# First stage of an attention and FFN kernel: the residual's copy, the weights' layout, the order of the projections and the hand-over to attention are changed

**Trace summary.** The page is one execution under the profiler, slowest core; times in us unless marked ns, Lnnn a source line. Parts: engine busy times, 40 slices in busy tenths (PEclk is TensorE's granted clock), DMA queues, the critical chain, the costliest instruction groups (busy, mean ns, idle before and its releaser), DMA issues.

```text
span 1514.8 us, 25870 instructions; the slowest of 8 cores (1504.0 to 1514.8 us)
## 1 busy us (share of the span) xinstructions
PE 1304.6 (86%) x6976; PEld 602.8 (40%) x6976; DVE 1120.1 (74%) x1605; ACT 906.5 (60%) x1124; POOL 77.3 (5%) x111
## 2 busy tenths in 40 slices
PE   1499995999998999999999888899899699889964
PEld 0244442444444444444444333344344244334422
DVE  2366743778888888888888776748899799979950
ACT  1143333898888888888988895444445345345410
POOL 2000000000000000000000000110000000000000
PEclk9999997999999999999999999999999799999977
DMA  9975625143424342523324443785556366554633
GB/s 189 230 223 171 200 92 94 30 82 67 82 54 82 54 81 54 95 54 81 68 44 82 85 151 85 132 160 153 136 170 174 112 186 169 163 143 144 163 90 77
DMA packets 109929, 178.07 MB, mean 118 GB/s; under 512 B 44848, under 2 KB 56112, under 8 KB 106960
## 3 DMA queue, kind: packets, MB, share of 16 engines
q1 hardware_dynamic: 93840, 127.85, 30.5%
q0 software_dynamic: 15952, 48.57, 18.7%
HBM read 156.52 MB, written 50.59 MB: 137 GB/s over the span
## 4 chain that ended last, share of the span: by engine, by line
PE 50%; DVE 15%; issue 13%; ACT 11%; DMA 9%; DVEq 1%; ACTq 0%; SPq 0%; POOL 0%; POOLq 0%
PE pss L538 11%; PE ps L628 10%; PE ps L599 10%; ACT eb L696 9%; PE psv L554 8%; DMA out<-xtile 6%; PE ps L614 3%; DVE m L828 2%; PE psp L486 2%; DVE FT L912 2%; DVE FT L911 2%; DVE FT L908 2%; DMA xtile<-x 2%; PE psp L498 1%; PE psk L518 1%
## 5 line engine op out<-in xcount | busy, mean ns | idle before, releaser
L696 ACT ACTIVATE eb<-pss 128x1024 bf16<-128x1024 f32 (+3 forms) x640 | 551.6, 897 | 89.5 <-PE pss L538 52.9
L538 PE MATMUL pss<-qh,k 112*128 112x512 bf16 (+3 forms) x1280 | 355.7, 347 | 50.4 <-ACT eb L696 35.5
L828 DVE TENSOR_TENSOR m<-m,eb 128x1024 bf16<-128x1024 bf16 (+2 forms) x528 | 312.7, 592 | 86.3 <-ACT eb L696 64.6
L554 PE MATMUL psv<-eb,v 128*128 128x512 bf16 (+3 forms) x1280 | 340.8, 347 | 0.2 <-ACT eb L696 0.2
L628 PE MATMUL ps<-W2C,HQ 128*128 128x512 bf16 x1024 | 246.2, 396 | 44.9 <-DVE HQ L916 41.7
L599 PE MATMUL ps<-xg,W1C 128*128 128x512 bf16 x1024 | 235.4, 384 | 0.0
L710 ACT ACTIVATE FT<-ps,b1t 128x512 f32<-128x512 f32 x128 | 86.8, 687 | 215.7 <-PE ps L599 164.7
L538 PEld LDWEIGHTS pss<-qh,k 112*128 112x128 bf16 x1280 | 109.2, 97 | 234.4 <-issue 191.8
L628 PEld LDWEIGHTS ps<-W2C,HQ 128*128 128x128 bf16 x1024 | 102.2, 101 | 179.2 <-issue 68.6
L554 PEld LDWEIGHTS psv<-eb,v 128*128 128x128 bf16 x1280 | 116.8, 97 | 88.5 <-issue 3.5
L599 PEld LDWEIGHTS ps<-xg,W1C 128*128 128x128 bf16 x1024 | 101.6, 99 | 125.2 <-issue 8.1
(11 more groups left out here) (84 smaller groups left out, 1239.6 us busy)
## 6 DMA issues: line engine op xcount, KB each, us to landing
W1C<-w1bf SPq DMA_DIRECT2D x128, 256.0 KB, 3.8
W2C<-w2bf SPq DMA_DIRECT2D x128, 256.0 KB, 2.9
xtile<-x SPq DMA_DIRECT2D x32, 512.0 KB, 5.7
out<-xtile SPq DMA_DIRECT2D x16, 512.0 KB, 6.0
k<-kst SPq DMA_DIRECT2D x16, 512.0 KB, 6.6
r<-rd SPq DMA_DIRECT2D x16, 512.0 KB, 4.9
w1bf<-w POOLq DMA_DIRECT2D x16, 512.0 KB, 5.6
w2bf<-w POOLq DMA_DIRECT2D x16, 512.0 KB, 5.6
```

What stands on the lines that cost most here:

```text
L538: ins = e.matmul(PSS[:, x.u % 2, c, 0:x.w], K[0:112, kt, key:key + 128], QH[0:112, x.h % 2, x.g * 512 + x.off:x.g * 512 + 512], start=True ...
L554: ins = e.matmul(PSV[:, x.grp % 2, x.off:512], VT[:, (x.h // 2) % 2, x.chunk + 16 * c, at:at + 128], EB[:, x.u % EBN, c, 0:x.w], start=(x. ...
L696: e.activation(EB[:, u % EBN, :, 0:x.w], PSS[:, u % 2, :, 0:x.w], AF.Exp, scale=SCALE96).then_inc(s_sex, 1)
L828: ins = e.tensor_tensor(m[:, :, x.off:512], m[:, :, x.off:512], eb, ALU.max)
```

**Old kernel.**

| what | value |
|---|---|
| median of 3 runs | 1517.27 us (1516.53 to 1518.75) |
| profiled execution | 1516.31 us, span of its slowest core 1514.8 us |
| span of the eight cores | 1504.0 to 1514.8 us |
| busy share of the span | TensorE 86%, VectorE 74%, ScalarE 60%, GpSimd 5% |
| TensorE busy in 0 to 20, 20 to 40, 40 to 60 us | 0.00, 3.89, 2.16 us |
| DMA share in the same | 0.99, 1.07, 1.06 |
| TensorE busy in 220 to 240, 240 to 260 us | 16.71, 8.17 us |
| DMA share in the same | 0.03, 1.03 |

**Computes.**

```python
# x: (4, 4096, 1024); H = 16 heads, DH = 64, DR = 32 rotary dims, DKV = 256
xn = layernorm(x)
q   = concat(heads(xn @ Wq), rope(heads(xn @ Wqr)))
lat = xn @ Wkvd
k   = concat(heads(lat @ Wku), rope(xn @ Wkr) for every head)
v   = heads(lat @ Wvu)
attn = causal softmax of (q k^T / sqrt(96)), with exp(lobo_log) in the denominator
out = x + (attn v) @ Wo + ffn(xn)      # ffn: 1024 -> 4096 -> 1024, piecewise-linear gelu
```

**Modification.**

- The residual isn't stored from xtile any more; 16 copies of 512 KB go from x to out, DRAM to DRAM, on GpSimd's queue during attention, alternating with the conversions of W2, and the conversions come at shorter steps (each 12 units, not 16).
- Wq, Wqr, Wkr and Wkvd are laid out by the host so that a partition's part is one long run; Wqr and Wq come in four pieces each with a semaphore each. The order of the queue is keys first, then both tables, then Wqr and Wq. Tables of odd blocks are loaded for 32 partitions only.
- In every block the key comes ahead of the latents; in the first round, latents of blocks 0 and 1 come ahead of the queries of block 0.
- The barrier is gone; each engine waits for what it needs. Buffers are placed in another order, so that K's early parts lie on buffers that are free early.
- The first K is evicted from PSUM to K directly, its halves by VectorE and ScalarE; the ones in V are written by GpSimd.

```diff
 def front_jobs():
...
+        own, other = ([Job("kr", G), Job("lat", G, 0), Job("lat", G, 1)] for G in (2 * k, 2 * k + 1))
+        queries = [Job("qr", 2 * k, m) for m in range(4)] + [Job("q", 2 * k, m) for m in range(8)]
+        if k == 0:
+            seq += own + [Job("T", i) for i in range(4, 8)] + other
+            ahead = [Job("T", i) for i in range(8, 12)]
+            for n, job in enumerate(queries):
+                seq.append(job)
+                if n in (4, 6, 8, 10):
+                    seq.append(ahead.pop(0))
+            continue
...
 def sync_prog(e):
...
                 e.wait_ge(s_xn, i - 3)
-                if (i // 4) % 2:
-                    e.wait_ge(s_xout[slot], 16 * (i // 8 + 1))
...
-            if (i // 4) % 2 == 0:
-                store(i)
...
-        barrier(e, 1)
-        for i in range(4):
-            e.dma_start(out=K[64:96, i, :], in_=kr_rp[:, :]).then_inc(s_krl, 16)
...
         load_q(0)
-        load_k(0)
+        load_q(1)
+        e.wait_ge(s_rope, last["kr"].rope)
+        e.wait_ge(s_xn, 32)
+        for i in range(4):
+            if i == 2:
+                e.wait_ge(s_pmm, last["q"].pmm)
+            e.dma_start(out=K[64:96, i, :], in_=kr_rp[:, :]).then_inc(s_krl[i], 16)
...
 def pe_prog(e):
-        e.wait_ge(s_wkv, 3 * 16)
+        e.wait_ge(s_idn, 16)
...
-                e.wait_ge(s_wqr, 32)
+                e.wait_ge(s_wqr[x.m], 16)
...
-        e.wait_ge(s_pmm, front[-1].pmm)
-        barrier(e, 1)
...
 def act_prog(e):
-        for n in range(1, 16, 2):
+        for n in (0, 1, 2, 3, 4, 5, 6, 7, 9, 11, 13, 15):
...
-                e.activation(KST[:, n * 512:(n + 1) * 512], bank, AF.Copy).then_inc(s_kea, 1)
+                e.activation(K[0:64, 1, n * 512:(n + 1) * 512], bank[64:128, :], AF.Copy).then_inc(s_kea, 1)
...
 def dve_prog(e):
-            e.memset(VT[:, b, :, 64:128], 1.0)
...
+            if n < 8:
+                e.tensor_copy(K[0:64, 0, i * 512:(i + 1) * 512], bank[0:64, :]).then_inc(s_kev, 1)
...
 def pool_prog(e):
-        for b in range(2):
-            e.dma_start(out=WQR[:, b, :, :], in_=by_row(wqrd[b])).then_inc(s_wqr, 16)
-        e.dma_start(out=WQ[:, :, :], in_=by_row(wqd)).then_inc(s_wq, 16)
         load_table(1)
+        for m in range(4):
+            e.dma_start(out=WQR[:, m, :, :, :].rearrange("p a b c -> p (a b c)"),
+                        in_=wqrd[m]).then_inc(s_wqr[m], 16)
+        for i in range(4):
+            e.dma_start(out=WQ[:, 2 * i:2 * i + 2, :, :].rearrange("p m b c -> p m (b c)"),
+                        in_=wqd[2 * i:2 * i + 2].rearrange("m p f -> p m f")).then_inc(s_wq[i], 16)
...
-        for i in range(36):
-            e.wait_ge(s_sex, 16 * (i + 1))
+        for i in range(52):
+            e.wait_ge(s_sex, 12 * (i + 1))
+            if i >= 20 and i % 2 == 0:
+                n = (i - 20) // 2
+                e.dma_start(out=outd[n * 128:(n + 1) * 128, :],
+                            in_=xd[n * 128:(n + 1) * 128, :]).then_inc(s_xout, 16)
+                continue
...
+        e.wait_ge(s_xout, 16 * 16)
```

More of the change, by code:

```diff
@@ L65, in front_jobs @@
     for k in range(4):
-        own = [Job("lat", 2 * k, 0), Job("lat", 2 * k, 1), Job("kr", 2 * k)]
-        own += [Job("qr", 2 * k, m) for m in range(4)] + [Job("q", 2 * k, m) for m in range(8)]
+        own, other = ([Job("kr", G), Job("lat", G, 0), Job("lat", G, 1)] for G in (2 * k, 2 * k + 1))
[8 more added lines that the diff above has]
+            continue
         ahead = [Job("T", 8 * k + 4 + i) for i in range(8 if k < 3 else 4)]
-        for n, job in enumerate(own):
+        for n, job in enumerate(own + queries):
             seq.append(job)
@@ L74, in front_jobs @@
         seq.extend(ahead)
-        seq += [Job("lat", 2 * k + 1, 0), Job("lat", 2 * k + 1, 1), Job("kr", 2 * k + 1)]
+        seq += other
     pmm = bank = eva = evd = rope = 0
@@ L155, in build_program @@
     xd = inp("x", [T, E])
[L156 to L159, removed]
+    wqd = inp("wq", [8, 128, 1024])
+    wqrd = inp("wqr", [4, 128, 2048])
+    wkrd = inp("wkr", [128, 512])
+    wkvdd = inp("wkvd", [128, 2048])
     wkud = inp("wku", [256, E])
@@ L195, in build_program @@
     s_cst, s_wat, s_w1f, s_w2f = sem("cst"), sem("wat"), sem("w1f"), sem("w2f")
-    s_xin, s_xout = [sem("xin%d" % i) for i in range(4)], [sem("xout%d" % i) for i in range(4)]
+    s_xin, s_xout = [sem("xin%d" % i) for i in range(4)], sem("xout")
     s_xnd, s_tbl = [sem("xndA"), sem("xndB")], [sem("tblA"), sem("tblB")]
-    s_wkv, s_wqr, s_wq = sem("wkv"), sem("wqr"), sem("wq")
+    s_idn, s_wkv, s_one = sem("idn"), sem("wkv"), sem("one")
+    s_wqr, s_wq = [sem("wqr%d" % i) for i in range(4)], [sem("wq%d" % i) for i in range(4)]
     s_var, s_sd, s_xn, s_tr, s_tev = sem("var"), sem("sd"), sem("xn"), sem("tr"), sem("tev")
@@ L206, in build_program @@
     s_pmm, s_rope = sem("pmm"), sem("rope")
-    s_bar = sem("bar")
     s_hmm, s_hev, s_t2, s_fg = sem("hmm"), sem("hev"), sem("t2"), sem("fg")
@@ L212, in build_program @@
     s_smm, s_sex, s_max = sem("smm"), sem("sex"), sem("max")
-    s_row, s_qro = sem("row"), [sem("qroA"), sem("qroB")]
+    s_row, s_qro = [sem("row%d" % i) for i in range(4)], [sem("qroA"), sem("qroB")]
     s_mrg, s_tp, s_mx = sem("mrg"), sem("tp"), sem("mx")
     s_pv, s_ys, s_rc, s_yn = sem("pv"), sem("ys"), sem("rc"), sem("yn")
-    s_krl = sem("krl")
+    s_krl = [sem("krl%d" % i) for i in range(4)]
     s_kld, s_qh = [sem("kldA"), sem("kldB")], [sem("qhA"), sem("qhB")]
@@ L245, in build_program @@
     xtile = sb("xtile", [128, 4, E], F32)
+    WQ = sb("wq_sb", [128, 8, 8, 128], BF16)
+    WQR = sb("wqr_sb", [128, 4, 2, 8, 128], BF16)
+    SLAB = sb("slab", [128, 3, 8, 512], BF16)
     xn = sb("xn", [128, 4, E], BF16)
[L247 to L251, removed]
     TB = sb("tb", [128, 2, 2, 512], F32)
@@ L257, in build_program @@
     WKR = sb("wkr_sb", [128, 8, 64], BF16)
-    WQR = sb("wqr_sb", [128, 2, 8, 512], BF16)
-    WQ = sb("wq_sb", [128, 8, 1024], BF16)
+    st6 = sb("st6", [128, 4, 2, 6], F32)
+    mv = sb("mv", [128, 4, 2], F32)
+    sd = sb("sd", [128, 4, 2], F32)
+    epst = sb("epst", [128, 1], F32)
     leave(len(ctx) - a0)
@@ L265, in build_program @@
     KST = sb("kst", [128, T], BF16)
+    QH = sb("qh", [128, 2, 2048], BF16)
     VT = sb("v", [128, 2, 32, 192], BF16)
-    QH = sb("qh", [128, 2, 2048], BF16)
     EB = sb("eb", [128, EBN, 2, 512], BF16)
@@ L297, in vhz @@
         e.wait_ge(s_vh, vh_n[0])
-    def barrier(e, n):
-        e.sem_inc(s_bar, 1)
-        e.wait_ge(s_bar, 5 * n)
     front, bank_job = front_jobs()
@@ L306, in build_program, with latents @@
     last_unit = [max(x.u for x in units if x.h == h) for h in range(H)]
+    last = {kind: [x for x in front if x.kind == kind][-1] for kind in ("lat", "kr", "q", "qr")}
+    KV0 = 12
+    def latents(i):
+        G = 2 * i if i < 4 else 2 * (i - 4) + 1
+        return [x for x in front if x.kind == "lat" and x.G == G][-1].eva
     def kv_step(u):
@@ L354, in sync_prog @@
             e.wait_ge(s_xin[slot], 8 * 16)
-            e.wait_ge(s_xout[slot], 4 * 16)
         for b in range(2):
@@ L366, in load_q @@
                 e.wait_ge(s_smm, last_unit[h - 2] + 1)
+            elif h == 0:
+                e.wait_ge(s_pmm, last["qr"].pmm)
+                e.wait_ge(s_eva, last["q"].eva)
+                for b in range(2):
+                    e.wait_ge(s_qro[b], 8 * 16)
             e.dma_start(out=QH[0:64, h % 2, :],
@@ L372, in load_k @@
         def load_k(j):
-            e.wait_ge(s_kev, 16 * j if j else 4)
-            if j == 0:
-                e.wait_ge(s_kea, 4)
+            e.wait_ge(s_kev, KV0 + 16 * j - 8)
             if j >= 2:
@@ L423, in sync_prog @@
         load_q(0)
-        load_k(0)
+        load_q(1)
[5 more added lines that the diff above has]
+            e.dma_start(out=K[64:96, i, :], in_=kr_rp[:, :]).then_inc(s_krl[i], 16)
         for h in range(H):
-            if h + 1 < H:
+            if 0 < h < H - 1:
                 load_q(h + 1)
@@ L482, in pe_prog @@
             if x.kind == "qr":
-                e.wait_ge(s_wqr, 32)
+                e.wait_ge(s_wqr[x.m], 16)
                 for b in range(2):
                     for dc in range(8):
-                        ins = e.matmul(PSP[:, x.banks[b] % 6, :], WQR[:, b, dc, x.m * 128:(x.m + 1) * 128],
+                        ins = e.matmul(PSP[:, x.banks[b] % 6, :], WQR[:, x.m, b, dc, :],
                                        xT[:, dc, :], start=(dc == 0), stop=(dc == 7))
@@ L489, in pe_prog @@
                 continue
-            if x.kind == "q":
-                e.wait_ge(s_wq, 16)
+            e.wait_ge(*((s_wq[x.m // 2], 16) if x.kind == "q" else (s_wkv, 32)))
             bank = PSP[:, x.banks[0] % 6, :]
@@ L494, in pe_prog @@
                 if x.kind == "q":
-                    ins = e.matmul(bank, WQ[:, dc, x.m * 128:(x.m + 1) * 128], xT[:, dc, :],
+                    ins = e.matmul(bank, WQ[:, x.m, dc, :], xT[:, dc, :],
```

(113 more changed lines are left out.)

**Predicted.** Until the first score the kernel was taken as bound by transfers at both ends and TensorE between; 28 + 7 + 12 = 47 us and some 3 us for a less cold TensorE gave 50 us less: 1467 us, between 1456 and 1483.

**Outcome.** The edit saved 0.86% of the run time.

The changed kernel takes 1504.07 us (median of 6, 1502.14 to 1510.65); the kernel before takes 1518.36 us beside it. The ratio is 0.9914 (95% interval 0.9891 to 0.9937): faster by 13 to 14 us, where 50 us were forecast.

The account below looks back on a forecast made before the run.

Parts of the forecast that it names:

- Hand-over: From the last front matmul to the first score: 13 us in place of 24.6, since K copy and barrier go.
- First latents at 20 to 25 us: Start of the front: without the residual's stores, first latents at 20 to 25 us, block 1 behind them.
- Queries of block 0 from about 40 us, and queries and block 1 done near 74 us in place of 102: Early front: without stores, queries paced by weight pieces; block 0's queries and block 1's keys end 28 us sooner.
- 7 us of waits for the residual's stores in later blocks: Rest of the front, 133.3 us before: some 7 us of waits for stores of later blocks go too.
- 3 us for a TensorE that starts the attention less cold: Start of the attention: some 3 us gained because TensorE begins it less cold.
- Later stages keep their work, the residual copies run under the attention: Attention and after: work unchanged, the residual copies run under the attention; no term in the sum.
- The way to end slower: Copies and last weight conversions share one queue; output projection and FFN stall over 55 us: 1522 us; slower had chance 0.03.

**Why the prediction was wrong in size.**

The direction was right; the main cause of the 13 to 14 us is the hand-over to the attention. From the front's last projection to the first score it takes 10.5 us in place of 24.6 (median of the cores 24.8), while the front, of which most of the gain was expected, ends as late as before on the median core (232.4 us in place of 232.5). With K's copy by DMA put back alone, the hand-over took 15.3 us and the kernel 1515.89 us, level with the kernel before (ratio 0.9997, 0.998 to 1.0013). Of what was lost with it only 4.8 us lie in the hand-over itself; the attention behind it was 5.5 us longer on the slowest core, by a colder start (2 us) and a longer wait for softmax sums (12.9 us in place of 9.4), and the FFN 1.6 us.

x is loaded in row tiles of 128 tokens, x0 to x31, four to a block.

- **Hand-over: forecast 13 us in place of 24.6, since K's copy and the barrier go; measured 10.5.** The total was right, but partly by luck, since its split was not as thought: put back by itself, K's copy cost 4.8 us there, not the 11.27 us that it took in the old chain. The other 9.3 us fall to the rest of the hand-over: before, K's rotated rows, its mask rows and the queries were all issued behind the barrier, from 238.6 us on. These parts weren't tried singly.
- **First latents at 20 to 25 us: measured 41.91 us.** The key and latents of block 0 waited for x6 (read at 35.52 us), not for their own last tile x3 (15.59 us): ScalarE takes the square root for tile i+3 before it evicts the transposed tile i from PSUM. The forecast left this look-ahead of the programs out.
- **Queries of block 0 from about 40 us, and queries and block 1 done near 74 us in place of 102: the step that failed.** Measured: queries from 78.41 us, done at 108.0 us. Instead of 28 us gained, 6 us were lost. The change itself put the queries behind block 1; block 1, whose last tile is x7, hung on x10 by the same look-ahead; and x10, issued at 47.59 us, was there at 67.57 us, after 19.89 us in transfer beside weights. TensorE stood still 19.65 us for it. So the new order wanted four more tiles of x, x7 to x10, before the first query. With the old order of the first round (queries of block 0 ahead of block 1) put back into the changed kernel, the queries ran from 46.20 us, the front ended at 206.8 us in place of 232.3, and the kernel took 1480.89 us (ratio to before 0.9769, 0.9741 to 0.9796). So 22 to 23 us of the missing gain were in the kernel, and the order covered them up; the front then ended 28.5 us sooner than before the change, of 35 that the forecast had for it. Two other edits confirm the chain: with the loads of Wq, Wku and Wvu held back until x10 was there, x10 was read at 52.37 us and the kernel took 1493.34 us; with ScalarE's eviction and VectorE's normalisation put ahead of their look-ahead, block 1 started at 48.86 us and the kernel took 1497.47 us, less than hoped, since VectorE then stood waiting for x10 with the rotations of keys and queries behind it.
- **7 us of waits for the residual's stores in later blocks: measured 9.0 us** (133.3 to 124.3 us from the end of block 0's queries and block 1's keys to the front's). Right.
- **3 us for a TensorE that starts the attention less cold: right, but covered up.** In the first 10 us of the attention the granted clock was 1.00 in place of 0.65 on the slowest cores, and ScalarE was busy 8.35 us in place of 6.03. On the two cores that waited least for softmax sums the attention took 657.4 and 657.3 us, against 661.4 before.
- **Later stages keep their work, the residual copies run under the attention: the cost of that was put at nothing, and wrong.** On the slowest core the attention got 3.9 us longer. The copies, with the weight conversions beside them, lay next to the loads for the last stages: SyncE's issues of W1 and Wo took 30.9 us there in place of 13.8, the sums of head 14 came back behind them, and VectorE waited 9.4 us. With the copies moved to the middle of the attention and the conversions at their old pace, that wait was gone on every core and the attention took 657 to 660 us. Whether this brings time stays open: that kernel took 1518.67 and 1519.25 us, with 612 to 618 us for the FFN at a granted clock of 0.89 to 0.90 on six cores, but 594 and 599 us at 0.94 to 0.95 on two. With the old order besides it was level with the old order alone (ratios 0.9757 and 0.9769), on a chip whose second die was granted less with the kernel before too. What lowers the clock isn't shown.
- **The way to end slower, copies and conversions that stall the output projection and the FFN by over 55 us, didn't come:** from the first FFN matmul to the end it took 593.0 us in place of 593.1 (591.8 to 593.7 on the median core).

In the sum: 28 + 7 + 12 + 3 = 50 us were forecast, and on the slowest cores -6.0 + 9.0 + 14.1 - 3.9 + 0.1 = 13.3 us came, the 13.2 us of the spans but for rounding; the -3.9 hold the warmer start and the wait for the sums.

On x10: a 512 KB load issued at 47.59 us landed after 19.89 us with weights on GpSimd's queue; with those weights held back it was issued at 47.28 us and read at 52.37 us, with no wait. The Trainium skill, "DMA: Bandwidth & Descriptors", section "Issuing engines are not separate DMA queues", says that transfers run on the same 16 DMA engines and interleave, whichever engine issued them; these two numbers agree with it.

**What to carry to other kernels.**

Before counting on bandwidth that a change frees, follow which transfer each in-order program waits for: here a look-ahead of three tiles in one engine made a block hang on a tile of a later block. Look for it in every engine: moved out of the way on ScalarE, it still held VectorE. Put jobs whose inputs are there ahead of jobs whose inputs are still in transfer; a new order costs what it makes wait, even if every transfer gets sooner. Work moved "under" a later stage lands next to that stage's own bursts, so look at what else is issued there.

**What the runs showed of the hardware.**

- SyncE's issue itself took longer beside other traffic: the eight first W1 issues took 9.70 us before, 20.54 us with residual copies and W2 conversions in transfer (1.2 and 2.6 us each), and 12.04 us with the copies moved earlier and the conversions at their old pace. Small transfers in program order behind them wait as well.
- A 512 KB load took 19.89 us beside weights in transfer, and at most 5.1 us (issued at 47.28, read at 52.37 us) with them held back.
- In both kernels whose copies were moved to the middle of the attention the FFN ran at a lower granted clock on part of the cores: 0.89 to 0.90 on six (612 to 618 us) and 0.94 to 0.95 on two (599 and 594 us); in the other 0.91 to 0.92 on four (602 to 609 us) and 0.93 to 0.94 on four (595 to 603 us). In the changed kernel it was 0.94 to 0.95 on all (592 to 596 us). That the edit brings it isn't shown.
- Which core is slowest was set by a wait of a few microseconds: with the old order alone the wait for the sums of head 14 ran from 1.2 us on core 0 to 14.4 us on core 7, and the attention from 657.4 to 671.3 us with it.
